# Rotating the software pipeline of a fused attention and ternary feed-forward kernel

### Which function is being tuned?

```python
def block(x):                                   # x: (8, 512, 256)
    q, k, v = heads(x @ Wqkv + bqkv)            # 16 heads of 16
    scores = einsum('bhid,bhjd->bhij', q, k) * 0.25
    scores += -(i - j) * slope[h]  if j <= i else -inf      # ALiBi, causal
    attn = softmax(scores) @ v
    x = layernorm(x + attn @ Wo + bo)
    wu, wg, wd = ternary(W_up), ternary(W_gate), ternary(W_down)
    # ternary(w): s = mean(|w|) + 1e-8;  clip(round(w / s), -1, 1) * s
    return layernorm(x + (silu(x @ wu.T) * (x @ wg.T)) @ wd.T)   # 1024 hidden
```

### Which lines change?

A list of its own (PRE) now holds batch 0's transposes, its first q and k projections, their writes and the first stack read. Each later list does these steps for the next batch, and holds all of its own batch's exp, pv, normalisation and output projection; the feed-forward stays one list behind. So the last list holds only the last batch's feed-forward. In SEVENTH the down projection sums in the two PSUM banks of the maxima. The q and k columns of the weights are loaded ahead of the v columns, the first stack read goes in four pieces (the first four heads first), and 16 and 18 constant rows are loaded in place of 32 each. All orders are new; of these only parts are shown.

```diff
-WARM_UP = 12
+WARM_UP = 9
...
     name, n = step[0], step[1] if len(step) > 1 else 0
-    if name == "exp" and n == 3 or name in ("pv", "nt", "nt_out") and n >= 2:
-        return -1
-    return 0 if name in NOW_STEPS else -1
+    if name == "tx" or name in ("qk", "qk_out", "split", "part_write") and n < 2 or step == ("stack_read", 0):
+        return 1
+    return -1 if name in AFTER_STEPS else 0
...
+AFTER_STEPS = ("ln1", "x1t", "x1_lo", "up", "gate", "swish", "swiglu", "hidden_hi", "down", "ffn_sum", "ffn_stats", "ln2", "store")
...
+PRE_ORDER = """
+    tx.0 bias_scale tx.1 qk.0 qk_out.0 load_consts.1 split.0 load_consts.0 qk.1 part_write.0.0 load_wo qk_out.1
+    part_write.0.1 part_write.0.2 split.1 part_write.1.0 part_write.1.1 bias_fold part_write.1.2 stack_read.0
+"""
 FIRST_ORDER = """
-    tx.0 tx.1 qk.0 qk.1 bias_scale v.0 qk_out.0 qk.2 split.0 qk_out.1 split.1 load_consts.0 split.2 load_wo
+    qk.2 qk.3 part_write.2.0 v.0 split.2 max.0.0 max.0.1 max.0.2 max.0.3 max.0.4 max.0.5 max.0.6 part_write.3.0
...
 LOOP_ORDER = """
-    tx.0 tx.1 exp.3.0 exp.3.1 exp.3.2 qk.0 exp.3.3 exp.3.4 qk.1 qk_out.0 split.0 exp.3.5 qk_out.1 exp.3.6 exp.3.7
-    pv.2.0 pv.2.1 exp.3.8 exp.3.9 qk.2 load_res split.1 pv.2.2 pv.2.3 pv.3.0 pv.3.1 part_write.0.0 part_write.0.1
-    pv.3.2 pv.3.3 nt.2 v.0 nt_out.2 nt.3 part_write.0.2 part_write.1.0 v_out.0 nt_out.3 at.0 v.1 v_out.1
-    part_write.1.1 at.1 wo.0.0 wo.0.1 wo.1.0 wo.1.1 v.2 part_write.1.2 stack_read.0 max.0.0 take.0.0 max.0.1 qk.3
...
+    qk.2 max.0.0 max.0.1 take.0.0 qk.3 take.0.1 v.0 max.0.2 ln1 x1t.0 max.0.3 x1t.1 max.0.4 v.1 v_out.0 take.0.2
...
+    mt_out.3 qk.0 exp.2.8 nt.0 ln2 exp.2.9 qk_out.0 pv.1.2 part_write.0.0 pv.1.3 nt_out.0 exp.3.0 exp.3.1 store
+    split.0 exp.3.2 qk.1 exp.3.3 part_write.0.1 exp.3.4 nt.1 exp.3.5 qk_out.1 exp.3.6 exp.3.7 exp.3.8 nt_out.1
+    exp.3.9 pv.2.0 split.1 pv.2.1 pv.2.2 pv.2.3 pv.3.0 nt.2 part_write.1.0 part_write.0.2 pv.3.1 pv.3.2
+    part_write.1.1 nt_out.2 pv.3.3 at.0 nt.3 nt_out.3 part_write.1.2 wo.0.0 at.1 wo.1.0 wo.0.1 wo.1.1 stack_read.0
...
 SEVENTH_ORDER = """
...
+    max.3.10 exp.2.3 swiglu.7 exp.2.4 take.3.8 exp.2.5 pv.1.1 pv.1.2 pv.1.3 take.3.9 take.3.10 down.0 down.1 nt.1
+    exp.2.6 mt.3 hidden_hi.7 down.2 down.3 mt_out.3 exp.2.7 exp.2.8 exp.2.9 down.4 exp.3.0 exp.3.1 down.5 exp.3.2
+    exp.3.3 exp.3.4 down.6 exp.3.5 exp.3.6 exp.3.7 exp.3.8 down.7 exp.3.9 pv.2.0 nt_out.1 ffn_sum.0 pv.2.1 pv.2.2
+    ffn_stats.0 ffn_sum.1 pv.2.3 pv.3.0 ffn_stats.1 pv.3.1 pv.3.2 pv.3.3 nt.2 nt_out.2 nt.3 at.0 nt_out.3 at.1 ln2
+    wo.0.0 wo.0.1 store wo.1.0 wo.1.1
...
 LAST_ORDER = """
-    exp.3.0 exp.3.1 exp.3.2 exp.3.3 exp.3.4 pv.2.0 exp.3.5 exp.3.6 exp.3.7 exp.3.8 pv.2.1 exp.3.9 pv.2.2 pv.2.3
-    pv.3.0 load_res pv.3.1 pv.3.2 pv.3.3 nt.2 nt_out.2 nt.3 nt_out.3 at_half.0 wo.0.0 wo.0.1 at_half.1 wo.1.0 ln1.0
...
+    ln1.0 x1t.0 x1_lo.0 up.0.0 swish.0.0 up.1.0 swish.1.0 gate.0.0 up.2.0 ln1.1 swiglu.0.0 swish.2.0 gate.1.0
...
-            sp.dma_start(wqkv[:, :, :], w_qkv.rearrange("(t p) n -> p t n", p=P)).then_inc(weights_in[0], 16)
+            w_columns = w_qkv.rearrange("(t p) n -> p t n", p=P)
+            sp.dma_start(wqkv[:, :, 0:2 * HID], w_columns[:, :, 0:2 * HID]).then_inc(weights_in[0], 16)
+            sp.dma_start(wqkv[:, :, 2 * HID:3 * HID], w_columns[:, :, 2 * HID:3 * HID]).then_inc(v_weights_in, 16)
...
+                        if first and half == 0:
+
+                            for g, landed in ((0, first_quad_in), (1, stack_in[0])):
+                                for t, stack in ((0, q_stack), (1, k_stack)):
+                                    sp_at_least(parts_written[t], PART_DMAS, b, PART_DMAS)
+                                    sp.dma_start(stack[0:DATA_ROWS, 4 * g:4 * g + 4, :].rearrange("p h n -> p (h n)"),
+                                                 slots_of(t).rearrange("s (d q h) n -> d q s (h n)", d=DH, q=2)[:, g]).then_inc(landed, 16)
+                            continue
...
-                            sp.dma_start(k_stack[DATA_ROWS:P, :, :].bitcast(U16), k_const).then_inc(weights_in[2], 16)
+                            sp.dma_start(k_stack[DATA_ROWS:STACK_ROWS, :, :].bitcast(U16),
+                                         k_const[0:STACK_ROWS - DATA_ROWS, :, :]).then_inc(weights_in[2], 16)
...
-                            mm = pe.matmul(bank[:, col:col + SEQ - P * j], k_stack[:, 4 * g + h, P * j:P * (j + 1)],
-                                           q_stack[:, 4 * g + h, P * j:SEQ], start=True, stop=True)
+                            mm = pe.matmul(bank[:, col:col + SEQ - P * j], k_stack[0:STACK_ROWS, 4 * g + h, P * j:P * (j + 1)],
+                                           q_stack[0:STACK_ROWS, 4 * g + h, P * j:SEQ], start=True, stop=True)
...
+                        sums, sums_filled = (max_bank, down_filled) if name == "SEVENTH" else (acc, acc_filled)
...
-                    elif kind == "qk_out":
+                    elif kind == "qk_out" and (name != "PRE" or step[1] == 0):
...
-                        dve.tensor_copy(hi, qk_rest[:, t, :]).then_inc(qk_hi_done, 1)
+                        if name == "PRE" and t == 1:
+                            dve.sem_inc(qk_hi_done, 1)
+                        else:
+                            dve.tensor_copy(hi, qk_rest[:, t, :]).then_inc(qk_hi_done, 1)
```

More of the change, by code:

```diff
@@ L133 @@
-    mt.3 mt_out.3 pv.1.1 exp.2.8 exp.2.9 pv.1.2 nt.0 pv.1.3 nt.1 ternary.1 ternary.2.2 nt_out.0 nt_out.1
+    qk.2 qk.3 part_write.2.0 v.0 split.2 max.0.0 max.0.1 max.0.2 max.0.3 max.0.4 max.0.5 max.0.6 part_write.3.0
+    take.0.0 max.0.7 max.0.8 take.0.1 take.0.2 max.0.9 take.0.3 take.0.4 v.1 max.0.10 max.1.0 take.0.5 take.0.6
+    split.3 take.0.7 take.0.8 part_write.2.1 take.0.9 max.1.1 part_write.2.2 max.1.2 take.0.10 take.1.0
+    part_write.3.1 max.1.3 take.1.1 max.1.4 mt.0 max.1.5 v.2 max.1.6 v_out.0 take.1.2 part_write.3.2 v_out.1 max.1.7
@@ new lines @@
+    take.1.3 take.1.4 max.1.8 stack_read.1 take.1.5 v_out.2 max.1.9 take.1.6 mt_out.0 v.3 max.1.10 take.1.7 take.1.8
+    max.2.0 take.1.9 load_next v_out.3 exp.0.0 take.1.10 max.2.1 exp.0.1 max.2.2 exp.0.2 load_weights.2.0 take.2.0
+    max.2.3 mt.1 tx.0 take.2.1 take.2.2 max.2.4 max.2.5 exp.0.3 exp.0.4 take.2.3 mt_out.1 take.2.4 exp.0.5
+    load_weights.0.0 max.2.6 exp.0.6 take.2.5 exp.0.7 max.2.7 exp.0.8 take.2.6 take.2.7 tx.1 max.2.8
+    load_weights.1.0 exp.0.9 exp.1.0 exp.1.1 max.2.9 exp.1.2 max.2.10 exp.1.3 take.2.8 take.2.9 load_weights.0.1
@@ new lines @@
+    exp.1.4 pv.0.0 take.2.10 mt.2 max.3.0 exp.1.5 exp.1.6 max.3.1 exp.1.7 load_res max.3.2 exp.1.8 abs_sum.0
+    mt_out.2 exp.1.9 max.3.3 take.3.0 take.3.1 qk.0 max.3.4 take.3.2 load_weights.2.1 max.3.5 pv.0.1 pv.0.2 pv.0.3
+    max.3.6 exp.2.0 max.3.7 exp.2.1 take.3.3 exp.2.2 load_weights.1.1 max.3.8 exp.2.3 max.3.9 qk_out.0 take.3.4
+    exp.2.4 exp.2.5 abs_sum.2 take.3.5 max.3.10 pv.1.0 take.3.6 part_write.0.0 take.3.7 take.3.8 abs_sum.1 take.3.9
+    pv.1.1 nt.0 exp.2.6 take.3.10 mt.3 qk.1 exp.2.7 split.0 exp.2.8 mt_out.3 exp.2.9 pv.1.2 nt_out.0 pv.1.3 exp.3.0
@@ L134 @@
+    exp.3.1 part_write.0.1 exp.3.2 exp.3.3 qk_out.1 nt.1 split.1 wsum exp.3.4 exp.3.5 exp.3.6 exp.3.7 nt_out.1
+    exp.3.8 pv.2.0 exp.3.9 pv.2.1 ternary.0 ternary.2.0 pv.2.2 pv.2.3 nt.2 ternary.2.1 pv.3.0 part_write.0.2 pv.3.1
+    pv.3.2 part_write.1.0 ternary.1 part_write.1.1 part_write.1.2 nt_out.2 pv.3.3 at.0 ternary.2.2 nt.3 nt_out.3
+    wo.0.0 wo.1.0 at.1 wo.0.1 stack_read.0 wo.1.1
 """
 SECOND_ORDER = """
-    exp.3.0 tx.0 tx.1 exp.3.1 exp.3.2 exp.3.3 qk.0 pv.2.0 qk_out.0 qk.1 exp.3.4 exp.3.5 pv.2.1 exp.3.6 exp.3.7
@@ L138 @@
[L138 to L156, removed]
+    max.0.0 v.0 max.0.1 v_out.0 qk.2 take.0.0 max.0.2 max.0.3 take.0.1 take.0.2 max.0.4 max.0.5 v.1 take.0.3 max.0.6
@@ new lines @@
+    take.0.4 take.0.5 take.0.6 max.0.7 qk.3 v.2 take.0.7 ln1 max.0.8 v_out.1 max.0.9 load_next x1t.0 x1t.1 take.0.8
+    split.2 x1_lo.0 max.0.10 x1_lo.1 take.0.9 v_out.2 up.0 part_write.2.0 up.1 part_write.2.1 max.1.0 gate.0
+    take.0.10 max.1.1 split.3 swish.0 take.1.0 part_write.3.0 swish.1 up.2 swiglu.0 max.1.2 gate.1 take.1.1 max.1.3
+    max.1.4 gate.2 take.1.2 hidden_hi.0 up.3 up.4 take.1.3 swish.2 swiglu.1 max.1.5 gate.3 part_write.2.2 swiglu.2
+    swish.3 hidden_hi.1 hidden_hi.2 down.0 max.1.6 part_write.3.1 max.1.7 gate.4 take.1.4 max.1.8 up.5
@@ new lines @@
+    part_write.3.2 take.1.5 down.1 max.1.9 mt.0 swish.4 take.1.6 stack_read.1 max.1.10 take.1.7 gate.5 swiglu.3
+    take.1.8 hidden_hi.3 up.6 up.7 swiglu.4 mt_out.0 max.2.0 swish.5 max.2.1 take.1.9 exp.0.0 take.1.10 gate.6
+    swiglu.5 hidden_hi.4 max.2.2 max.2.3 take.2.0 take.2.1 swish.6 down.2 v.3 hidden_hi.5 take.2.2 max.2.4 take.2.3
+    swish.7 max.2.5 v_out.3 take.2.4 down.3 exp.0.1 max.2.6 tx.0 swiglu.6 hidden_hi.6 take.2.5 take.2.6 tx.1 exp.0.2
+    max.2.7 exp.0.3 take.2.7 max.2.8 gate.7 mt.1 max.2.9 take.2.8 exp.0.4 swiglu.7 qk.0 take.2.9 mt_out.1 exp.0.5
@@ new lines @@
```

(55 more changed lines are left out.)

149 lines of the change are left out of this document (74 added, 75 removed).

### Where does the old version spend its time?

One profiled execution on the slowest core, in us unless ns is written; L12 is line 12 of the kernel. 1 busy time (PEld: TensorE's weight loads), 2 busy tenths in 40 slices (PEclk: granted clock), 3 DMA queues, 4 the chain that ended last, 5 costly groups with the idle time before them and its releaser, 6 DMA issues.

```text
span 631.7 us, 13130 instructions
## 1 busy us (share of the span) xinstructions
PE 589.6 (93%) x4158; PEld 343.4 (54%) x4158; DVE 495.4 (78%) x1260; ACT 318.0 (50%) x591; POOL 296.7 (47%) x504
## 2 busy tenths in 40 slices
...
GB/s 209 314 233 18 36 218 145 107 3 76 243 157 28 3 200 166 133 1 76 240 160 23 1 204 161 133 1 77 239 171 12 1 193 175 102 2 63 6 1 35
DMA packets 47505, 68.98 MB, mean 109 GB/s; under 512 B 4816, under 2 KB 43600, under 8 KB 44368
## 3 DMA queue, kind: packets, MB, share of 16 engines
...
## 4 chain that ended last, share of the span: by engine, by line
PE 75%; DVE 13%; DMA 5%; issue 4%; ACT 1%; POOL 1%; SPq 1%; DVEq 0%; POOLq 0%; ACTq 0%
PE ring L662 16%; PE acc L604 11%; PE max_bank L574 10%; PE ring L592 9%; PE acc L675 8%; PE ring L554 6%; PE ring L639 3%; PE ring L559 3%; DMA k_stack<-k_slots 2%; DVE neg_max L862 2%; PE ring L612 2%; PE max_bank L577 2%; DVE max_bank L858 2%; DVE z L894 1%; PE ring L648 1%
## 5 line engine op out<-in xcount | busy, mean ns | idle before, releaser
L732 ACT ACTIVATE probs<-ring 128x512 f32<-128x512 f32 x320 | 171.6, 601 | 85.9 <-PE ring L592 65.4
L994 POOL TENSOR_SCALAR_AFFINE_SELECT probs<-probs 128x256 f32<-128x256 f32 (+1 forms) x320 | 119.7, 400 | 120.4 <-ACT probs L732 119.6
L858 DVE CUSTOM_DVE_ANT_0 max_bank<-max_bank,causal_wide 128x384 f32<-128x384 f32 (+1 forms) x256 | 157.8, 637 | 12.5 <-PE max_bank L574 10.1
L574 PE MATMUL max_bank<-k_stack,q_stack 112*128 112x384 bf16 (+3 forms) x512 | 134.0, 310 | 15.0 <-DMA k_stack<-k_slots 8.1
L1030 POOL TENSOR_TENSOR hidden_lo<-hidden,hidden_hi 128x512 f16<-128x512 f32 (+1 forms) x72 | 75.1, 1049 | 105.4 <-ACT hidden_hi L768 104.7
L592 PE MATMUL ring<-q_stack,k_stack 128*128 128x512 bf16 (+3 forms) x512 | 105.3, 303 | 3.8 <-DMA q_stack<-max_parts 3.5
L756 ACT ACTIVATE gating<-ring,tanh_scale 128x512 f32<-128x512 f32 (+1 forms) x72 | 45.9, 640 | 79.7 <-PE ring L662 79.5
L604 PE MATMUL acc<-probs,v_ones 128*32 128x512 f32 (+3 forms) x1024 | 82.6, 442 | 0.9 <-POOL probs L994 0.8
L574 PEld LDWEIGHTS max_bank<-k_stack,q_stack 112*128 112x128 bf16 x512 | 50.6, 99 | 59.6 <-DVE neg_max L858 24.9
L592 PEld LDWEIGHTS ring<-q_stack,k_stack 128*128 128x128 bf16 x512 | 44.4, 99 | 56.2 <-issue 29.7
L862 DVE TENSOR_REDUCE neg_max<-max_bank 128x2 f32<-128x512 f32 (+1 forms) x96 | 64.1, 687 | 13.1 <-PE max_bank L577 13.0
...
...
## 6 DMA issues: line engine op xcount, KB each, us to landing
...
```

The lines of the kernel that those rows point to most:

```text
L574: mm = pe.matmul(o, q_stack[0:MAX_ROW, 4 * g + h, P * tile:P * (tile + 1)], k_stack[0:MAX_ROW, 4 * g + h, 0:width], start=True, stop=tile ...
L732: rg.drained(act.activation(probs[:, g % 2, n, :], rg.bank(step)[:, :], ACT.Exp), step)
L858: dve.tensor_tensor_reduce(scores, scores, causal_wide[:, SEQ - width:SEQ], -1.0, LOWEST_START, ALU.add, ALU.min, neg_max[:, g, first_col: ...
L994: return pool.affine_select(out=v, in_=v, compare_op=ALU.is_ge, fill=0.0, base=0, pattern=([[0, blocks]] if blocks > 1 else []) + [[1, P]] ...
```

### What were the times without the change?

| | before |
|---|---|
| median of 3 runs | 638.29 us (637.81 to 638.43) |
| profiled execution | 633.38 us, span 631.7 us |
| PE (TensorE matmul) busy | 589.6 us, 93% of the span |
| DVE (VectorE) busy | 495.4 us, 78% |
| ACT (ScalarE) busy | 318.0 us, 50% |
| POOL (GpSimd) busy | 296.7 us, 47% |
| DMA | 68.98 MB, mean 109 GB/s |
| mean granted clock of TensorE | 0.977 |

### What was predicted before the run?

TensorE was taken to bound the middle, with gains only at the ends: 638.3 - 5 (first waits) - 4 (45 to 55 us) - 4 (end) = 625 us, between 614 and 635, with 0.88 for faster.

### What happened to the run time?

Change in run time: -2.4%.

The kernel after takes 622.12 us (median of 4 runs, 620.85 to 624.18), the kernel before in all its runs beside it 638.05 us. The ratio is 0.9757, with a 95% interval of 0.9726 to 0.9788. The forecast was 625 us. Of the kernel after, the profiled execution took 621.73 us; of the kernel before it took 633.38 us, 4.7 us less than the median, so the two traces show 11.7 us of span where the medians show 16.

A forecast was written before the change was run, and what follows sets the result against it.

The forecast's parts named there:

- The middle gives nothing: From 192 to 268 us TensorE is the bound; moving steps between lists could return about 4 us in all, none counted.
- Five us off the two waits for the first weights and the first stack: At the start: 1.5 us off the weights' wait, 3 off the first stack's, perhaps 0.5 from a copy leaving VectorE's split.
- Four us of slack from 45 to 55 us, from the second half's stack coming earlier: From 45 to 55 us TensorE is busy 7.03 of 10 us; an earlier second half's stack gives 4 us.
- Four us at the end, by down matmuls among the last exponentials: At the end, down matmuls of the batch before fill the last maxima copy (1.70 us) and nine exponentials (4.52): 4 us.
- The way to the other side: Stack read 2 us late in each of seven later batches: 14 us lost, about 639 us; chance of slower 0.08.

### Why was the prediction right?

The forecast was 625 us, 13 us less; measured are 622.1 us, 16 less. Main cause: about half of the gain is the order of the loads in the first 45 us, and the other half are the new lists of the engines' steps, which pay in the first batch. With the first loads and the place of the feed-forward weights both put back as before, the kernel took 630.0 us, between the two: 7.8 us of the gain are gone and 7.2 are left (by the ratios to the kernel before, 10 and 5.5). The sum came nearer than its terms: the 4 us counted at the end gave nothing clear and batch 1 lost 3.6 us that nobody counted, but the start and the first batch gave more than forecast. That it came out at 625 is in part luck.

*The middle gives nothing: right, nearly.* TensorE was busy 75.42 of 76 us there and is 75.33 now. A loop batch went from 71.1 to 70.8 us, 1.6 us for five.

*Five us off the two waits for the first weights and the first stack: right that they count, wrong in size and place.* I sized the weights' wait by the one execution with a profile, where the load took 7.2 us. In other executions with the weights in one load and the constants right behind, it took 7.8 to 10.1 us; in the kernel after the q and k columns took 4.9 us. The row was a lucky one, which fits that the profiled execution of before was 4.7 us below the median. With the loads whole again the kernel took 630.8 us, 8.7 more, and the first maxima came at 32.3 us instead of 24.8; with the stack read alone left in pieces it took 629.2. So by these medians the weights and constants are worth 7.0 us and the read in pieces 1.6, where I gave 1.5 to the first wait and 3 to the second, with the fewer constants counted in the second. The 1.6 us are within the noise of the times; from the landing of the weights to the first maxima it took 18.4 us with the pieces and 20.2 without. I also left out that a late first projection can run at half the clock: with the read alone left in pieces eight matmuls took 6.26 us, and 3.67 in the kernel after and in the profiled execution of before. The granted clock fell to 0.50 (1.2 GHz) after TensorE had idled in that wait; the Trainium skill (TensorE: Matmul & The Clock Gate, Part 1: The HAM clock gate) says that an idle TensorE drops to 1.2 GHz and returns to 2.4 GHz when kept busy, and this trace agrees.

*Four us of slack from 45 to 55 us, from the second half's stack coming earlier: right in mechanism.* That stack now goes ahead of the 3 MB of feed-forward weights, and the third group of maxima, which needs it, begins at 42.2 us instead of 50.2. With these weights alone put ahead of it again it began at 50.4 us and the kernel took 630.9 us; in that trace 2.9 us were lost ahead of the first maxima, to a slow first load, and 6.8 us between these and batch 1's. But the terms don't add. The third group needs both an early first group and its own stack, so either put back costs 8.7 us, and both together 7.8. The trace explains why moving that read's issue alone didn't help the kernel before (641.8 us): the write ahead of it took 10.59 us behind the weights, and TensorE waited 7.09 us for the 4 KB copies of the maxima, now behind the read. The Trainium skill (DMA: Bandwidth & Descriptors, Queues, rings and completion order) says that each DMA engine consumes descriptors "in ring order", which fits this.

*What the sum lacked: the lists shorten the first batch by more than that stack.* From batch 0's first maxima to batch 1's it took 71.9 us before and 61.4 after, and 62.2 with the first loads and the feed-forward weights' place both put back, where the third group began at 49.3 us, hardly earlier than before. TensorE was busy 58.7 of 72 us there at a granted clock of 0.86 before, and 51.7 of 61 us at 0.94 after. Some 2 us of the 7 are work that moved out (a projection and the bias fold less, a v step more); the other 5 us, an estimate from these rows, are the same matmuls at the higher clock. Given to the kernel before, the loads in pieces alone saved 4 us (633.8 against 637.8), and this stretch stayed at 71.7 us.

*Four us at the end, by down matmuls among the last exponentials: this is the step that failed.* I took the copy and the exponentials in the chain for time in which TensorE had little to do, but in the kernel before it was busy 9.55 of 10 us from 575 to 585 us, where the copy and most of the exponentials stand. With no down matmul held back the kernel took 623.5 us, 1.3 more (3.9 by the ratios, with overlapping intervals), and from batch 7's first maxima to the end 102.6 us against 102.2. In one list with their batch fewer exponentials trail (8 in a row, 4.1 us of ScalarE, against 15 and 7.75 us before), but the end as a whole gained nothing clear: it took 101.7 to 103.5 us in four traces with the lists of before and 102.2 to 105.1 us in five with the new ones, which hold 1.7 us more of v steps there.

*The way to the other side* was a late stack read in each of the seven later batches. It didn't happen: in the loop TensorE waits for no stack read, and a batch takes 70.8 us. Something was lost where I didn't look: batch 1 takes 77.7 us to batch 2's first maxima instead of 74.1. About 1 us of that is moved work, and TensorE idles 3.6 us in place of 1.6, with GpSimd quantising the down weights from 77 to 94 us ahead of the normalisation that TensorE's work waits for.

Open: what the clock alone is worth, since the 15 extra matmuls that were to hold it up in the kernel before, while TensorE waits for the first stack, ended 3.1 us too soon (641.0 us, slower than before for a reason not found); and what the shorter warm-up costs or saves, since it was never changed alone.
